# Three attentions: outputs made feature-major by 32-column value weights, scores with queries as weights over four key groups

**Profiler page.** The page is one execution under the profiler, slowest core; times in us unless marked ns, Lnnn a source line. Parts: engine busy times, 40 slices in busy tenths (PEclk is TensorE's granted clock), DMA queues, the critical chain, the costliest instruction groups (busy, mean ns, idle before and its releaser), DMA issues.

```text
span 130.3 us, 3015 instructions; the slowest of 8 cores (128.6 to 130.3 us)
## 1 busy us (share of the span) xinstructions
PE 121.3 (93%) x1163; PEld 103.8 (80%) x1163; DVE 89.2 (68%) x192; ACT 66.3 (51%) x130; POOL 65.9 (51%) x68
## 2 busy tenths in 40 slices
PE   5879999999989999999989789999999988989992
PEld 2258889998759978999958669999988878779981
DVE  0648998996489999798999976440001169899471
ACT  4039969977493486679515263520270120863620
POOL 7672899998939609599892604100000000688100
PEclk9999998888899999999999999999999999999999
DMA  2999887996000000000000000000000000000013
GB/s 95 190 307 248 203 248 199 286 314 273 13 0 0 5 0 0 3 5 0 0 5 0 5 0 0 0 0 5 0 0 0 0 3 5 0 0 5 15 35 111
DMA packets 4333, 8.40 MB, mean 64 GB/s; under 512 B 736, under 2 KB 1888, under 8 KB 4064
## 3 DMA queue, kind: packets, MB, share of 16 engines
q1 hardware_dynamic: 4176, 8.06, 21.4%
q10 hardware_dynamic: 144, 0.15, 0.4%
HBM read 7.69 MB, written 0.52 MB: 63 GB/s over the span
## 4 chain that ended last, share of the span: by engine, by line
PE 73%; DVE 14%; issue 4%; DMA 3%; ACT 2%; POOL 1%; SPq 0%; DVEq 0%
PE banks L437 22%; PE banks L453 13%; PE banks L467 11%; PE banks L483 9%; PE banks L506 6%; PE banks L493 5%; PE banks L407 4%; DVE rmax L849 3%; DMA tok_even<-in_x 3%; PE banks L519 2%; DVE prob L853 2%; DVE k_B L805 1%; DVE o L862 1%; DVE stats L913 1%; ACT q L615 1%
## 5 line engine op out<-in xcount | busy, mean ns | idle before, releaser
L1064 POOL TENSOR_TENSOR prob<-prob,rmax 128x512 f32<-128x512 f32 x15 | 16.8, 1128 | 30.7 <-DVE rmax L849 30.3
L650 ACT ACTIVATE prob<-banks 128x512 f32<-128x512 f32 x24 | 13.3, 598 | 9.1 <-PE banks L493 8.8
L849 DVE TENSOR_REDUCE rmax<-prob 128x8 f32<-128x512 f32 x24 | 15.9, 677 | 1.2 <-POOL prob L1058 1.2
L467 PE MATMUL banks<-w_M,prob 128*128 128x256 f32 x64 | 14.5, 379 | 0.0
L493 PE MATMUL banks<-consts,prob 128*128 128x128 f32 x96 | 13.9, 282 | 0.2 <-POOL prob L1064 0.2
L467 PEld LDWEIGHTS banks<-w_M,prob 128*128 128x128 f32 x64 | 11.9, 190 | 1.5
L667 ACT ACTIVATE prob<-banks,consts 128x256 f32<-128x256 f32 x16 | 6.5, 476 | 12.0 <-PE banks L437 12.0
L493 PEld LDWEIGHTS banks<-consts,prob 128*128 128x128 f32 x96 | 10.9, 143 | 1.7 <-DVE prob L853 0.5
L881 DVE TENSOR_TENSOR tok_odd<-banks,x_and_bias 128x256 f32<-128x256 f32 x4 | 1.7, 425 | 14.9 <-PE banks L467 14.9
L1058 POOL TENSOR_TENSOR prob<-prob,maskB_off 128x512 f32<-128x512 f32 x7 | 10.0, 1461 | 1.9 <-DVE prob L840 1.9
L527 PE MATMUL banks<-blank 128*128 128x512 bf16 x27 | 8.7, 463 | 1.3 <-POOL half L1009 1.3
(11 more groups left out here) (153 smaller groups left out, 290.5 us busy)
## 6 DMA issues: line engine op xcount, KB each, us to landing
...
brow<-in_rows SPq DMA_DIRECT2D x1, 384.0 KB, 10.5
...
```

What stands on the lines that cost most here:

```text
L467: last = nc.tensor.matmul(b[:, 0:H], g[u][:, m, k, t * P:(t + 1) * P], raw["M_2"][:, 2 * m + k, :], start=(m == 0 and k == 0), stop=(m == ...
L650: nc.scalar.activation(prob[u][:, r, :, :].rearrange("p n k -> p (n k)"), b, ACT.Exp).then_inc(exped[u][r], 1)
L849: nc.vector.tensor_reduce(rmax[u][:, r, :], by_row(u, r), AX.X, ALU.max).then_inc(piece_step[u][r], 1)
L1064: nc.gpsimd.tensor_tensor(p3, p3, rmax[u][:, r, :].unsqueeze(2).broadcast_to([P, BL * TILE, S]), ALU.subtract).then_inc(piece_step[u][r], 1)
```

**Old kernel.**

- time, median of 3: 132.39 us (132.19 to 132.43)
- profiled execution: 132.11 us, span 130.3 us on its slowest core
- spans of the cores: 128.6 to 130.3 us
- busy: PE / PEld / DVE / ACT / POOL: 121.3 / 103.8 / 89.2 / 66.3 / 65.9 us
- chain that ended last: PE 73%, DVE 14%, issue 4%, DMA 3%, ACT 2%, POOL 1%

**Computes.**

```python
def attention(q, k, v, mask):
    scores = jnp.einsum('bhqd,bhkd->bhqk', q, k) / jnp.sqrt(jnp.float32(HD))
    scores = scores * mask - 10000.0 * (1.0 - mask)
    probs = jax.nn.softmax(scores, axis=-1)
    return jnp.einsum('bhqk,bhkd->bhqd', probs, v)
...
x = x + merge_heads(attention(q, k, v, ltor_mask)) @ w_ao + b_ao       # A, on layernorm(x)
x = x + merge_heads(attention(q, k, v, cross_mask)) @ w_co + b_co      # B, keys and values of ctx
x = x + gelu(layernorm(x) @ w1 + b1) @ w2 + b2                         # M
x = x + jnp.tanh(gate) * (attention(x @ Wq.T, a @ Wk.T, a @ Wv.T) @ Wo.T)  # C, a = layernorm(ctx)
```

**Patch.** The values become the weights (two heads, 32 columns) and the turned probabilities move, 64 queries of one sequence at a time; the four 32-row groups of a bank hold four pairs of heads. A block of ones as weights gives every feature row its sum of exponentials. The output thus comes feature-major, and oT on TensorE is gone. In the scores one copy of q is the weights (64 columns) and k, stored in four masked copies, moves with 256 columns; h is now the outer loop, the sequence the inner. Keys take four ScalarE instructions or one VectorE instruction in place of two, queries one in place of two, value rows four halves in place of two. Masks are stored per tile with 64 columns, not 128. The orders of all engines and the bank homes are laid anew, and the head permutation of the weights on the host is gone.

```diff
-VW = HD + 1
...
-WARM = {("A.zT", 0): 12, ("A.Q1", 0): 3, ("A.oT", 0): 3, ("B.oT", 0): 3, ("B.AO", 1): 3, ("C.S1", 1): 3}
+WARM = {("A.zT", 0): 12, ("A.K0", 0): 3, ("B.K0", 0): 3, ("B.zT", 0): 3, ("B.AO", 1): 3, ("C.Q1", 1): 4}
...
-        q2 = per_unit("q2", [P, KC, UB, 2, S])
-        kAC, kB = per_unit("k2_AC", [P, KC, UB, 2, S]), per_unit("k2_B", [P, KC, UB, 2, S])
+        q2 = per_unit("q2", [P, KC, TOK])
+        kAC, kB = per_unit("k2_AC", [P, KC, 4, TOK]), per_unit("k2_B", [P, KC, 4, TOK])
...
-        vAC, vB = (per_unit(f"v_{n}", [P, T, 2, NPAIR, TILE, VW]) for n in ("AC", "B"))
+        vAC, vB = (per_unit(f"v_{n}", [P, T, TILE, NPAIR, 2, HD]) for n in ("AC", "B"))
...
-        rden = per_unit("rden", [P, T, TILE, NPAIR])
-        o = per_unit("o", [P, UB, NPAIR, HD])
+        rden = per_unit("rden", [P, T, KC, P])
+        o = per_unit("o", [P, T, KC, P])
...
         def of_tile(m, a, r):
             t = r // HALVES
-            m = m if a == "A" else m[:, t * TILE:(t + 1) * TILE, :]
-            return m.rearrange("p b k -> p (b k)").unsqueeze(1).broadcast_to([P, BL, TILE * S])
+            m = m if a == "A" else m[:, t, :]
+            return m.unsqueeze(1).broadcast_to([P, NH // 2, S])
...
-        def output_home(name, b, u):
-
-            nb = TILE if name[-1] in "01" else UB
-            at_ = int(name[-1]) * P if name[-1] in "01" else 0
-            dst = (mop[0] if name in PARTED else xf)[u][:, :, at_:at_ + nb * S].rearrange("p e (b q) -> p e b q", b=nb)
+        def output_home(name, u):
+
+            dst = (mop[0] if name in PARTED else xf)[u]
+            if name[-1] in "01":
+                t = int(name[-1])
+                dst, src = dst[:, :, t * P:(t + 1) * P], o[u][:, t]
+            else:
+                dst, src = dst[:, :, :].rearrange("p k (t q) -> p k t q", t=T), o[u][:, :, :, :].rearrange("p t k q -> p k t q")
             if name[0] == "C":
                 done = turned_last[u][int(name[-1])]
             else:
                 done = (x_high if name in PARTED else x_ready)[u]
-            return dst, done, b[:, 0:nb * P].rearrange("p (b e q) -> p e b q", b=nb, e=2)
+            return dst, done, src
+
+        def outputs_scaled(eng, name, u):
+            for t in [int(name[-1])] if name[-1] in "01" else range(T):
+                eng.wait_ge(out_step[u][t], scaled(name[0]))
...
                 for c in range(KC):
-                    for b2 in range(TILE):
-                        for h in range(HALVES):
+                    for h in range(HALVES):
+                        for b2 in range(TILE):
                             rows_ = slice(h * S, (h + 1) * S)
-                            b = bs[h].rearrange("p (c s b k) -> p c s b k", c=KC, s=2, b=TILE)
-                            mm = nc.tensor.matmul(b[:, c, :, b2, :],
-                                                  q2[u][rows_, c, t * TILE + b2].rearrange("p e q -> p (e q)"),
-                                                  k2[a][u][rows_, c, t * TILE + b2], start=True, stop=True)
+                            dst = bs[h][b2 * S:(b2 + 1) * S, c * 4 * S:(c + 1) * 4 * S].rearrange("p (j k) -> p j k", j=4)
+                            mine = slice((t * TILE + b2) * S, (t * TILE + b2 + 1) * S)
+                            mm = nc.tensor.matmul(dst, q2[u][rows_, c, mine], k2[a][u][rows_, c, :, mine],
+                                                  start=True, stop=True)
...
             def values(a, t, u):
 
-                pe.wait_ge(v_ready[a][u], TILE)
+                pe.wait_ge(v_ready[a][u], 1)
                 for h in range(HALVES):
                     pe.wait_ge(exped[u][HALVES * t + h], ATT.index(a) + 1)
                 b = claim(f"{a}.O{t}", u)
-                w = TILE * VW
-                for m in range(NPAIR):
-                    hp, n = divmod(m, BL)
-                    for e in range(2):
-                        last = nc.tensor.matmul(b[e * S:(e + 1) * S, m * w:(m + 1) * w],
-                                                prob[u][:, t * HALVES + hp, n, e * S:(e + 1) * S],
-                                                vz[a][u][:, t, e, m, :, :].rearrange("p b v -> p (b v)"),
-                                                start=True, stop=True)
+                pair = 2 * HD
+                for c in range(KC):
+                    for b2 in range(TILE):
+                        for j in range(4):
+                            hp, jp = divmod(j, 2)
+                            nc.tensor.matmul(b[j * pair:(j + 1) * pair, c * P + b2 * S:c * P + (b2 + 1) * S],
+                                             vz[a][u][:, t, b2, c * 4 + j, :, :].rearrange("p e v -> p (e v)"),
+                                             prob[u][:, t * HALVES + hp, c * 2 + jp, b2 * S:(b2 + 1) * S],
+                                             start=True, stop=True)
+                for c in range(KC):
+                    for j in range(4):
+                        hp, jp = divmod(j, 2)
+                        last = nc.tensor.matmul(b[j * pair:(j + 1) * pair, (KC + c) * P:(KC + c + 1) * P], ones,
+                                                prob[u][:, t * HALVES + hp, c * 2 + jp, :], start=True, stop=True)
                 filled(last, f"{a}.O{t}", u)
...
-            def turn_out(name, u):
-                a = name[0]
-                ts = [int(name[-1])] if name[-1] in "01" else range(T)
-                for t in ts:
-                    pe.wait_ge(out_step[u][t], scaled(a))
-                b = claim(name, u)
-                for n, b2 in enumerate(t * TILE + i for t in ts for i in range(TILE)):
-                    last = nc.tensor.transpose(b[:, n * P:(n + 1) * P], o[u][:, b2].rearrange("p m f -> p (m f)"), ident[:, :])
-                filled(last, name, u)
...
             def queries(a, m, u):
                 b = wait_full(act, f"{a}.Q{m}", u)
-                act.wait_ge(small_done, 3)
-                q_all = b[:, 0:TOK].rearrange("p (b q) -> p b q", b=UB)
-                for e in range(2):
-                    if a == "C":
-                        last = nc.scalar.activation(q2[u][:, m, :, e, :], q_all, ACT.Copy, scale=qscale[:, e:e + 1])
-                    else:
-                        last = nc.scalar.activation(q2[u][:, m, :, e, :], q_all, ACT.Identity,
-                                                    bias=qbias[:, "AB".index(a), e, m:m + 1], scale=qscale[:, e:e + 1])
+                act.wait_ge(small_done, 2)
+                q_all = b[:, 0:TOK]
+                if a == "C":
+                    last = nc.scalar.activation(q2[u][:, m, :], q_all, ACT.Copy, scale=SCALE)
+                else:
+                    last = nc.scalar.activation(q2[u][:, m, :], q_all, ACT.Identity,
+                                                bias=qbias[:, "AB".index(a), m:m + 1], scale=SCALE)
                 last.then_inc(q_ready[m][u], 1)
 
             def keys(a, m, u):
                 b = wait_full(act, f"{a}.K{m}", u)
-                act.wait_ge(small_done, 3)
+                act.wait_ge(small_done, 2)
                 if a == "C":
                     for r in range(R):
                         act.wait_ge(bank_full[HOME[f"A.s{r}", u]], NTH[f"A.s{r}", u])
-                k_all = b[:, 0:TOK].rearrange("p (b k) -> p b k", b=UB)
-                for s in range(2):
+                k_all = b[:, 0:TOK]
+                for j in range(4):
                     if a == "C":
-                        last = nc.scalar.activation(k2[a][u][:, m, :, s, :], k_all, ACT.Copy, scale=parity[:, 2 + s:3 + s])
+                        last = nc.scalar.activation(k2[a][u][:, m, j, :], k_all, ACT.Copy, scale=quarter[:, j:j + 1])
                     else:
-                        last = nc.scalar.activation(k2[a][u][:, m, :, s, :], k_all, ACT.Identity,
-                                                    bias=kbias[:, "AB".index(a), s, m:m + 1], scale=parity[:, 2 + s:3 + s])
+                        last = nc.scalar.activation(k2[a][u][:, m, j, :], k_all, ACT.Identity,
+                                                    bias=kbias[:, "AB".index(a), j, m:m + 1], scale=quarter[:, j:j + 1])
                 last.then_inc(k_ready[a][m][u], 1)
 
             def value_rows(a, u):
                 b = wait_full(act, a + ".V", u)
-                act.wait_ge(zeroed["B" if a == "B" else "A"][u], 2)
+                act.wait_ge(zeroed["B" if a == "B" else "A"][u], 1)
                 if a == "C":
                     for t in range(T):
                         act.wait_ge(bank_full[HOME[f"A.O{t}", u]], NTH[f"A.O{t}", u])
                 for b2 in range(TILE):
-                    rows_ = slice(b2 * S, (b2 + 1) * S)
-                    dst = vz[a][u][rows_].rearrange("p t e m b v -> p (t e m) b v")[:, :, b2, 0:HD]
-                    nc.scalar.activation(dst, b[rows_].rearrange("p (n f) -> p n f", f=HD), ACT.Copy).then_inc(v_ready[a][u], 1)
```

(170 more changed lines are left out.)

71 lines of the change are left out of this document (24 added, 47 removed).

**Forecast.** VectorE was taken to set the pace where the change acts, with TensorE close in C. 132.4 us plus 10.5 for reciprocals, less 3 for turns and shorter chains, less 1 for masks and queries, gave 139 us, range 130 to 147.

**After the run.** The edit cost 15.6% of the run time.

The changed kernel took 152.88 us (152.44 to 153.14) against 132.29 us (132.03 to 132.43) of the kernel before, a ratio of 1.156, 95% interval 1.153 to 1.159: slower by 20.6 us. The forecast was 139 us, range 130 to 147.

What follows compares the result with a forecast made beforehand.

Steps and rivals of the forecast that it cites:

- the reciprocal's time grows with its elements: VectorE's twelve reciprocals: 256 elements a row instead of 16, an estimated 1.5 us each, 1.28 more than before.
- 15 us added to VectorE 10.5 would delay the kernel: Of 15 us added by reciprocals, 4 show in attention B, 2.5 in A after idle time, 4 in C.
- the sum's silence on TensorE's clock: The forecast sum, 132.4 plus 10.5 less 3 less 1, has no term for a change of TensorE's clock.
- the direct part: The delay from longer reciprocals on VectorE in attentions A, B and C, forecast as plus 10.5 us.
- The saving of 4 us: 3 us from removed turning matmuls and shorter chains, 1 us from smaller masks and queries.
- the column groups overlap: TensorE's value products and sums: four column groups run overlapped, so TensorE comes out even, less the turns.
- The strongest way to the other side: Reciprocal's excess is a fixed cost, about 0.5 us each; turns and shorter chains win, 129.5 us; faster had chance 0.24.
- The rival that the re-laid orders are the cause: From the experiments, not the prediction: newly laid orders and longer key copies cost most; no chance given.

**Why the prediction missed, with the right cause and too small a size.**

The main cause of the measured 20.6 us is the reciprocal on VectorE. Feature-major outputs need the sum's inverse on every feature row, so each of the twelve reciprocals reads 256 elements a row instead of 16, and one takes 1750 ns instead of 253. It costs in two ways: VectorE's own delay, and a lower TensorE clock behind the waits that this delay makes. With the reciprocals replaced by multiplications of the same size (419 ns; the division left out) the changed kernel takes 131.46 us instead of 152.79 on the same chip, 0.7 us less than the kernel before. With wide reciprocals put into the kernel before and nothing else changed, that kernel takes 1.154 times as long, on a chip with a lower clock (168.04 against 145.61 us); the whole change gave 1.156.

Point by point:

- **That the reciprocal's time grows with its elements**, to an estimated 1.5 us for 256, was right in kind. Measured, the two sizes give (1750 - 253) / 240 = 6.2 ns an element over a fixed part of 153 ns, and the whole instruction came out 15% above the estimate. The estimate had one size to go by: it borrowed a fixed part of 168 ns from other operations and put the rest into a rate of 5.3 ns.
- **That of 15 us added to VectorE 10.5 would delay the kernel** was about right. With TensorE kept at full clock by zero matmuls the kernel took 144.27 us, with the reciprocals replaced by multiplications 131.46, a difference of 12.8 us. One premise behind it was misread: VectorE was said to set the pace in attention A, but in that stretch of the kernel before TensorE was busy for 20.39 of 21.00 us and VectorE for 17.36. How much of the 12.8 us falls into each attention was not separated.
- **The step that failed is the sum's silence on TensorE's clock.** The prediction added up VectorE's delays and took every other instruction at its old duration; the term for the clock was nothing, without a reason. But pairs of long reciprocals left TensorE idle for 2.6 us ahead of an output projection of A, for 3.4 ahead of one of B, and for 1.6, 1.5 and 0.8 us in the last pieces of C. The matmuls behind ran at a granted clock down to 0.50 (a mean of 0.61 in one window of B): 3.35 us for a projection of A that took 1.73, 3.10 and 3.75 us for two of B that take 1.97. Filling these waits with 56 more zero matmuls brought the clock back to 1.00 in them and gave back 8.5 us (152.79 to 144.27). The longer projections account for an estimated 6.6 us of it: 1.6 in A, 2.9 in B, and 2.0 in C, where they took 5.5 us on the chain of waits against 3.5 before. The clock term alone takes 139 out of its range; with it, the 2.3 us missing in the direct part and the 3.3 us of saving that did not come (next point), the sum is 153.
- **The saving of 4 us** (3 for the turns and shorter chains, 1 for masks and queries) was too large. Without the reciprocals the change gains 0.7 us, ratio 0.9945 (0.992 to 0.997). The stand-in multiplication is 0.17 us longer than the old reciprocal, 2 us of VectorE work in all, so a little more may be hidden in it. On TensorE the saving is there: it is busy for 117.2 us in that kernel against 121.3 before. But the span fell by only 1.2 us, and GpSimd's share of the chain of waits rose from 1% to 10%. That the re-laid orders or the longer copies of the keys took back the rest is likely and not shown, as no run changed them without the reciprocals. At 0.81 of the clock the same kernel gained 2.7 us of 145.6.
- **That the column groups overlap** was right: a value tile takes 0.58 us for 16 products of 64 columns and 0.48 for 8 sums of 128, where one after another they would take an estimated 3.5 us at the pace of a projection (four products of 256 columns in 1.73 us). All scores keep TensorE busy for 13.0 us as before. The Trainium skill (TensorE: Matmul & The Clock Gate, Why this matters for your kernels) lists small-M products, each placed in a column group of its own, as a gain in speed; the trace agrees, with 18 ns a record of 64 columns.
- **The strongest way to the other side**, a fixed excess and 0.5 us a reciprocal, did not happen. The kernel in which the instruction takes 0.42 us shows what its sum of 129.5 us was worth: 131.46, 2 us more, as the saving in it is the same one that did not come.

The rival that the re-laid orders are the cause was tested: the changed kernel in the orders and bank homes of before still took 1.143 times as long as the kernel before, on the chip where wide reciprocals alone gave 1.154. And in the new orders, without the reciprocals, nothing of the loss is left (131.46 against 132.19 us).
